# A four-layer kernel: the biases of a quantized feed-forward moved into TensorE, the opening of a mixture of experts reordered, and matrices loaded one stage ahead

## The edit

Layer 0: the first bias is added by TensorE. ScalarE lays a diagonal of 1/(the scale) per token, TensorE multiplies it by `b1` in fp32 and then accumulates the integer product on top, so Gelu reads PSUM with the scale; VectorE's scaling is gone. The second bias is added to x ahead, by GpSimd, and the output is added to x by VectorE; the copy of the turned input goes to ScalarE. Loops are unrolled.

```diff
 # layer-0 feed-forward, VectorE
-                if ahead >= 1:
-                    dve.wait_ge(ff.hr_rounded, b * TPB + TPB)
-                    scale_hidden(b + 1)
+            for b in range(B):
+                dve.wait_ge(ff.gelu_done, b * TPB + TPB)
+                ffn_quantize(dve, wscale, b, h, ha, hinv, hscale[:, b % 2], 1, hr, ff.h_chain, ff.hr_rounded)
+                if b + 2 < B:
+                    ffn_statistics(dve, sh, ff, b + 2)
+                if b:
+                    add_out(b - 1)
+                if b + 2 < B:
+                    ffn_quantize_x(dve, sh, ff, b + 2)
 # ScalarE
+            def lay_diagonal(b):
+                act.wait_ge(ff.back_ready, b + 1)
+                act.wait_ge(ff.h_ps, b * TPB)
+                for t in range(TPB):
+                    act.activation(diag[:, t], sh.ident[:], ACT.Copy, scale=ff.back[:, t:t + 1]).then_inc(ff.diag_ready, 1)
+            for b in range(B):
                 ffn_integers(act, ff, b, hr, hq, ff.hr_ready, ff.hq_ready)
+                if b + 1 < B:
+                    gelu(b + 1)
                 for t in range(TPB):
                     act.wait_ge(ff.hqT_ps, b * TPB + t + 1)
                     act.activation(hqT[:, t], hqT_p[t][:].bitcast(BF16), ACT.Copy).then_inc(ff.hqT_ready, 1)
+                if b + 2 < B:
+                    lay_diagonal(b + 2)
                     ffn_integers(act, ff, b + 2, xr, xq, ff.xr_ready, ff.xq_ready)
+                    keep_xqT(b + 2)
 # TensorE
+            def add_b1(b):
+                for t in range(TPB):
+                    pe.wait_ge(ff.diag_ready, b * TPB + t + 1)
+                    if b:
+                        pe.wait_ge(ff.gelu_done, (b - 1) * TPB + t + 1)
+                    for n in range(2):
+                        pe.matmul(h_p[t][:, n], diag[:, t], b1[:, n * 512:(n + 1) * 512], start=True, stop=False)
...
-                if ahead >= 2:
+                if b + 2 < B:
+                    add_b1(b + 2)
                     take_in(b + 2)
```

Layer 1: statistics, norms and transposes of the feed-forward go by four tiles, not eight, and its first products wait for two small inputs alone. The five matrices of layer-2 attention are loaded into the place of this stage's used-up weights while its batches run:

```diff
+            sp.wait_ge(merged, 8 + 4 * NCH)
+            for n, name in enumerate(("L2_wk", "L2_wv", "L2_wq", "L2_wg", "L2_wo")):
+                sp.dma_start(nx.w[:, n], d[name]).then_inc(nx.loaded, 16)
 # layer-2 attention, TensorE
-            pe.wait_ge(w_loaded, 16 * len(WEIGHTS))
+            pe.wait_ge(nx.loaded, 16 * 5)
```

Layer-2 attention also loads the weights of the shared expert and of expert 0 and splits them, half of one expert's weights per pair of batches:

```diff
+def high_early(act, ex, i):
+    s, cols = early_part(i)
+    act.wait_ge(ex.w_loaded, 16 * s + 16)
+    act.activation(ex.w_split[:, s, 0, cols], ex.w_stage[:, cols], ACT.Copy).then_inc(ex.w_high, 1)
+def low_early(dve, ex, i):
+    s, cols = early_part(i)
+    dve.wait_ge(ex.w_high, i + 1)
+    dve.tensor_tensor(ex.w_split[:, s, 1, cols], ex.w_stage[:, cols], ex.w_split[:, s, 0, cols].bitcast(F32), ALU.subtract)\
+       .then_inc(ex.w_low, 1)
```

Layer-2 experts: 9 own tiles come first and 7 last; the opening goes by groups of four tiles with the first two products between them; GpSimd splits an expert's input part and its output part apart, each once its slot part is free:

```diff
-        OWN, LAST = (7, 9) if gated else (0, 0)
+        OWN, LAST = 9, 7
 # GpSimd
             def split(s):
                 pool.wait_ge(w_loaded, 16 * s + 16)
...
+                    pool.wait_ge(in_ps, pool.value_load(in_ends[0:1, e:e + 1], min_val=N_IN * (OWN + 1), max_val=N_IN * (OWN + TILES)))
+                pool.tensor_copy(w_split[:, k, 0, 0:WIN], w_stage[:, 0:WIN]).then_inc(w_high, 1)
...
+                pool.tensor_copy(w_split[:, k, 0, WIN:W2], w_stage[:, WIN:W2]).then_inc(w_high, 1)
...
 # VectorE
+            masks()
+            gate(0)
+            low_xnT(3)
+            choose()
+            gate(1)
+            route()
+            low_hT(0)
 # TensorE
+            turn_tokens(0)
+            turn_tokens(1)
+            project_in(0)
+            turn_tokens(2)
+            router(0)
+            router(1)
+            turn_tokens(3)
+            router(2)
+            router(3)
+            project_in(1)
+            turn_h(0)
+            ranks()
```

More of the change, by code:

```diff
@@ L41 @@
 SLOTS3 = 4
+W2 = 2 * KD * I2 + -(-I2 // P) * D
+SLOTS2 = 2
 PAIR = 2 * TPB
@@ L725, in _, with add_bias, add_out @@
         def _(pool):
-            def batch(b, ahead):
+            def add_bias(b):
+                pool.tensor_tensor(tiles(x_batch(sh, b)), tiles(x_batch(sh, b)), over_tiles(b2[:]), ALU.add).then_inc(ff.x_done, 1)
+            add_bias(0)
+            ffn_take_in(pool, sh, ff, 1)
+            add_bias(1)
+            for b in range(B):
                 for t in range(TPB):
                     ffn_clamp(pool, ff, b, hr, t, ff.hr_rounded, ff.hr_ready)
-                if ahead >= 2:
+                if b + 2 < B:
                     ffn_take_in(pool, sh, ff, b + 2)
[L731 to L739, removed]
+                    add_bias(b + 2)
         @block.vector
         def _(dve):
[L743 to L758, removed]
-                if ahead >= 1:
-                    dve.wait_ge(ff.hr_rounded, b * TPB + TPB)
-                    scale_hidden(b + 1)
-                if ahead >= 2:
-                    ffn_statistics(dve, sh, ff, b + 2)
-                    ffn_quantize_x(dve, sh, ff, b + 2)
+            def add_out(b):
                 dve.wait_ge(ff.out_ps, b + 1)
@@ L788, in gelu @@
             def gelu(b):
                 for t in range(TPB):
-                    act.wait_ge(ff.h_scaled, b * TPB + t + 1)
-                    act.activation(h[:, t], h[:, t], ACT.Gelu).then_inc(ff.gelu_done, 1)
-            def batch(b, ahead):
+                    act.wait_ge(ff.h_ps, b * TPB + t + 1)
+                    if b:
+                        act.wait_ge(ff.hr_rounded, (b - 1) * TPB + t + 1)
+                    act.activation(h[:, t], h_p[t].rearrange("p a f -> p (a f)"), ACT.Gelu, scale=xscale[:, b % 2, t:t + 1])\
+                       .then_inc(ff.gelu_done, 1)
@@ L794, in batch @@
+            lay_diagonal(0)
+            keep_xqT(0)
+            gelu(0)
+            lay_diagonal(1)
+            ffn_integers(act, ff, 1, xr, xq, ff.xr_ready, ff.xq_ready)
+            keep_xqT(1)
+            for b in range(B):
                 ffn_integers(act, ff, b, hr, hq, ff.hr_ready, ff.hq_ready)
+                if b + 1 < B:
+                    gelu(b + 1)
                 for t in range(TPB):
@@ L819, in take_in @@
                 pe.wait_ge(ff.xqT_ready, b + 1)
-                pe.wait_ge(ff.h_scaled, b * TPB)
                 for t in range(TPB):
                     for n in range(2):
-                        ins = product(pe, h_p[t][n][:], [xqT[:, t, c * P:(c + 1) * P] for c in range(KD)],
-                                      [w1q[:, c, n * 512:(n + 1) * 512] for c in range(KD)])
+                        for c in range(KD):
+                            ins = pe.matmul(h_p[t][:, n], xqT[:, t, c * P:(c + 1) * P], w1q[:, c, n * 512:(n + 1) * 512],
+                                            start=False, stop=(c == KD - 1))
                     ins.then_inc(ff.h_ps, 1)
-            def batch(b, ahead):
+            pe.wait_ge(ff.w1_ready, 1)
+            for b in range(2):
+                add_b1(b)
+                take_in(b)
+            pe.wait_ge(ff.w2_ready, 1)
+            for b in range(B):
                 for t in range(TPB):
@@ L1379, in _, with stage_l12, l1_ffn @@
                 job(len(jobs) - TPB + t)
-def stage_l1_ffn(nc, sh, d):
+def stage_l12(nc, sh, d):
+    with ExitStack() as ctx:
+        nx = Shared()
+        nx.w = ctx.enter_context(nc.sbuf_tensor("e_w", [P, 5, KD, D], F32))
+        nx.loaded, = semaphores(nc, ctx, "e", "projections_loaded")
+        l1_ffn(nc, sh, d, nx)
+        stage_l2(nc, sh, d, nx)
+def l1_ffn(nc, sh, d, nx):
     with ExitStack() as ctx:
@@ L1428, in _ @@
         def _(sp):
+            for dst, name in GATES:
+                sp.dma_start(dst[:], d[name]).then_inc(g_loaded, 16)
             for dst, name in WEIGHTS:
@@ L1450, in statistics @@
             def statistics(g):
[L1451 to L1463 removed]
+                at = g % 2 * LN
@@ new lines, in statistics @@
+                for t in range(LN):
+                    ins = dve.bn_stats(sh.bn6[:, at + t, :], x_tile(sh, g * LN + t))
+                ins.then_inc(stats, 1)
+                dve.wait_ge(stats, 2 * g + 1)
+                for t in range(LN):
+                    ins = dve.bn_aggr(sh.mv[:, at + t, :], sh.bn6[:, at + t, :])
+                ins.then_inc(stats, 1)
+                dve.wait_ge(stats, 2 * g + 2)
+                dve.tensor_scalar(sh.var[:, at:at + LN], sh.mv[:, at:at + LN, 1], LN_EPS, None, ALU.add).then_inc(stats_ready, 1)
@@ new lines, in normalize, with keep_turned @@
+            def normalize(g):
+                at = g % 2 * LN
+                dve.wait_ge(rstd_ready, g + 1)
+                if g >= 2:
+                    dve.wait_ge(xnT_ps, (g - 1) * KD)
+                for t in range(LN):
+                    ins = dve.tensor_scalar(xn[:, at + t], x_tile(sh, g * LN + t), sh.mv[:, at + t, 0:1], sh.rstd[:, at + t:at + t + 1],
+                                            ALU.subtract, ALU.mult)
+                ins.then_inc(xn_ready, 1)
+            def keep_turned(g):
+                for c in range(KD):
```

(152 more changed lines are left out.)

508 lines of the change are left out of this document (192 added, 316 removed).

## What the kernel has to compute

```python
def bitlinear(x, W, b):                      # layer 0, twice, 256 -> 1024 -> 256
    w_scale = clip(mean(abs(W)), EPS)
    Wq = clip(round(W / w_scale), -1, 1) * w_scale
    x_scale = clip(max(abs(x), axis=-1), EPS)
    xq = clip(round(x * (127 / x_scale)), -128, 127) * (x_scale / 127)
    return xq @ Wq.T + b
# layer 0:  x + bitlinear(gelu(bitlinear(norm(x), W1, b1)), W2, b2)

# layer 1 feed-forward: gates from the tokens' mean, weights merged per batch
g = mean(relu(x @ gate_w1.T + gate_b1) @ gate_w2.T + gate_b2, over tokens)
mW1, mW2 = W1 + g . TW1, W2 + g . TW2        # then gelu(x @ mW1.T + mb1) @ mW2.T + mb2

# layer 2 attention: one head, softmax(q k') v, times sigmoid(x @ Wg + bg), @ Wo
# layer 2 experts: one shared, 7 routed, top 2 of each token, width 704
expert(h, g, u, d) = (silu(h @ g.T) * (h @ u.T)) @ d.T
probs = softmax(x @ wr.T + rb); scores, idx = top_k(probs, 2)
out = shared(x) + sum of weight_e * expert_e(x)
```

## The kernel as it stood

| | |
|---|---|
| median of 3 runs | 2408.55 us |
| the profiled execution | 2405.95 us, span 2404.2 us |
| TensorE busy | 2028.1 us (84%) |
| VectorE busy | 1509.7 us (63%) |
| ScalarE busy | 1113.8 us (46%) |
| GpSimd busy | 905.5 us (38%) |
| mean granted TensorE clock | 0.92 |
| granted clock in tenths, slices 1 to 10 of 40 | 9 9 9 9 9 7 7 6 7 9 |
| idle of TensorE before its experts' products (L140), ended by GpSimd's split (L1928) | 21.3 us |
| four scalings of a batch's hidden layer on VectorE (L751) | 2.73 us |
| copy of the turned input on VectorE (L745) | 0.42 us |
| two Gelus on ScalarE (L791) | 1.99 us |
| two turns of integers on ScalarE (L261); two copies to hqT (L797) | 2.27 us; 2.14 us |

### One profiled run, no edit

The page is one execution under the profiler, slowest core; times in us unless marked ns, Lnnn a source line. Parts: engine busy times, 40 slices in busy tenths (PEclk is TensorE's granted clock), DMA queues, the critical chain, the costliest instruction groups (busy, mean ns, idle before and its releaser), DMA issues. The chain is left out here.

```text
span 2404.2 us, 37425 instructions
## 1 busy us (share of the span) xinstructions
PE 2028.1 (84%) x12669; PEld 1710.4 (71%) x12676; DVE 1509.7 (63%) x3484; ACT 1113.8 (46%) x2445; POOL 905.5 (38%) x695
## 2 busy tenths in 40 slices
PE   5889855469999899999879988958997897996895
PEld 5788843257777677777658877757997897775784
DVE  6988878657888877777645115663443446665565
ACT  4777734446767677777511433312332232221442
POOL 5666523344454444545300000027224424211762
PEclk9999977679999999999989999958998998897898
DMA  5010000010000000000035001013222304310323
GB/s 186 14 60 15 6 1 0 23 63 5 10 5 10 23 5 10 5 10 1 1 126 196 0 15 38 9 75 121 73 76 106 108 26 118 128 48 35 100 86 145
DMA packets 52567, 125.21 MB, mean 52 GB/s; under 512 B 13028, under 2 KB 28525, under 8 KB 49078
## 3 DMA queue, kind: packets, MB, share of 16 engines
q1 hardware_dynamic: 35222, 95.02, 11.4%
q0 software_dynamic: 6816, 18.62, 2.4%
q10 hardware_dynamic: 10368, 9.44, 1.3%
HBM read 99.59 MB, written 23.48 MB: 51 GB/s over the span
## 5 line engine op out<-in xcount | busy, mean ns | idle before, releaser
L999 POOL TENSOR_TENSOR c_probs<-c_probs,c_rsums 128x1024 f32<-128x1024 f32 x128 | 242.3, 1894 | 259.4 <-DVE c_rsums L1085 259.4
L1089 DVE TENSOR_TENSOR c_probsT<-bank,c_probsT 128x1024 fp32r<-128x1024 f32 x128 | 156.0, 1219 | 137.9 <-ACT c_probsT L1205 137.7
L116 POOL TENSOR_TENSOR rstd<-var,minus_half 128x2 f32<-128x2 f32 (+2 forms) x44 | 39.0, 885 | 482.3 <-DVE var L104 482.3
L1200 ACT ACTIVATE c_probs<-bank,c_negmax 128x512 f32<-128x512 f32 x256 | 174.5, 685 | 45.1 <-DVE c_negmax L1081 44.4
L1205 ACT ACTIVATE c_probsT<-bank 128x1024 fp32r<-128x1024 f32 x128 | 131.4, 1026 | 83.0 <-PE bank L1339 83.0
L401 POOL TENSOR_TENSOR a_probs<-a_probs,a_rsums 128x1024 f32<-128x1024 f32 x64 | 121.8, 1904 | 116.6 <-DVE a_rsums L472 116.6
L1081 DVE TENSOR_REDUCE c_negmax<-bank 128x2 f32<-128x1024 f32 x128 | 156.0, 1218 | 3.3 <-PE bank L1330 1.4
L1339 PE MATMUL bank<-ident,c_probs 128*128 128x128 f32 x1024 | 136.5, 277 | 15.3 <-POOL c_probs L999 8.1
L1354 PE MATMUL bank<-c_probsT,c_v 128*128 128x256 f32 x1024 | 141.2, 291 | 9.7 <-DVE c_probsT L1089 3.9
L1354 PEld LDWEIGHTS bank<-c_probsT,c_v 128*128 128x128 f32 x1024 | 129.3, 193 | 20.2 <-issue 11.9
L1339 PEld LDWEIGHTS bank<-ident,c_probs 128*128 128x128 f32 x1024 | 114.2, 142 | 32.6 <-issue 20.0
(11 more groups left out here) (491 smaller groups left out, 6061.0 us busy)
## 6 DMA issues: line engine op xcount, KB each, us to landing
f_w_stage<-in_L_w SPq DMA_DIRECT2D x9, 2176.0 KB, 7.7
d_pieces<-in_L_tw SPq DMA_DIRECT2D x32, 512.0 KB, 4.6
h_w_stage<-in_L_w SPq DMA_DIRECT2D x8, 1024.0 KB, 6.8
x_sorted<-zero SPq DMA_DIRECT2D x1, 4864.0 KB, 21.1
y_sorted<-f_y ACTq DMA_DIRECT2D x38, 128.0 KB, 1.7
f_xs<-x_sorted ACTq DMA_DIRECT2D x34, 128.0 KB, 2.0
c_w_stage<-in_L_w SPq DMA_DIRECT2D x8, 512.0 KB, 4.4
c_ctxT<-in_ctxT SPq DMA_DIRECT2D x16, 256.0 KB, 2.8
```

Of the source, the lines that this page charges most:

```text
L999: pool.tensor_tensor(probs[:, U % NB], probs[:, U % NB], rsums[:, U % 4].unsqueeze(2).to_broadcast([P, 2, SK]), ALU.mult)\
L1089: dve.tensor_tensor(probsT[:, :, 1, U % TPB], turned_p, probsT[:, :, 0, U % TPB].bitcast(F32), ALU.subtract)\
L1200: act.activation(probs[:, U % NB, par], s_p[U % 2][:, par], ACT.Exp, bias=negmax[:, U % 4, par:par + 1], accum_out=sums[:, U % 4, par:par ...
```

## Timing with the edit

Faster: a run takes 2.5% less time than it did.

The changed kernel takes 2348.06 us, median of 4 runs (2343.25 to 2354.38); the kernel before took 2409.01 us in the same job. The ratio is 0.9747, 95% interval [0.9716, 0.9779]: 61 us faster, where 29 were forecast. The profiled execution of after is its slowest, 2354.38 us, so its span is only 51.5 us under that of before (2404.2).

The account below looks back on a forecast made before the run. The prediction took the kernel as a chain of stages run one after the other, so each stage's loss is the kernel's. Gains of 5 + 3 + 5 + 9 + 8 - 1 = 29 us gave 2380 us, range 2360 to 2397.

Parts of the forecast that it names:

- the four stages that were to gain: Layer-0 feed-forward 5 us, layer-1 feed-forward 3, layer-2 attention 5, layer-2 experts 9 for the opening and 8 for split weights.
- 8 of the 21.3 us: Layer-2 experts: TensorE's 21.3 us idle before split weights shrinks by some 8, expert 0 split early, others in two parts.
- the layer-0 loop: Layer-0 feed-forward: ScalarE's copy waits for TensorE's bias products, integers and Gelu behind it; 14 us per batch, 5 us gained.
- the price of the products: Layer-0 feed-forward: four fp32 matmuls of 512 columns cost TensorE 3.6 us per batch, about 7 at the low clock.
- the 13 us at the high clock: Layer-0 feed-forward: the new loop adds up to about 13 us per batch with the clock high, 17.5 with it low.
- The order of the experts' opening: Layer-2 experts: two more own tiles, 13 us of work, ahead of the routed ones, routing some 4 us later: minus 9.
- the routing 4 us later: Layer-2 experts' opening: the routing itself comes some 4 us later, behind tile 1.
- Layer-1 feed-forward, forecast 3 us: Start of layer-1 feed-forward: norms in fours instead of eights bring the first transposes 3 us forward, TensorE then nearly dense.
- Layer-2 attention, forecast 5 us: Start of layer-2 attention: with matrices loaded ahead TensorE needs just the context, minus 5 us; early weight splits lie in waits.
- two more barriers: Kernel as a whole: two added barriers cost 1 us, taken off the sum of gains.
- The rival by which the clock stays low in layer 0 and the waits for weights remain: Layer-0 batches take 17.5 us, 23 us lost, weight stalls remain: about 2415 us; slower was given 0.05.

## Afterwards

### Why the prediction was too small

The time forecast was 2380 us (2360 to 2397), the sum of gains 29 us; measured were 2348.06 us and 61. "Faster" was right, and so were three of the four stages that were to gain. The sum was wrong by half, in two terms above all.

**The main cause of the speed is that the experts' weights are split in two parts, each released on its own last read.** The forecast gave this 8 of the 21.3 us that TensorE waited for split weights. With the split put back in one piece the kernel took 2375.15 us, so it is worth 27.1 us. Two errors lie in that term.

- The waits vanished, they did not shrink. They came from short experts. The split weights lie in two slots, so GpSimd may refill a slot only when the expert two places back has done with it, and with a short expert in between TensorE stood waiting 13.38 us and 6.68 us for the new weights. The new split shortens what must be waited for (CAST and subtraction of the input part, 2.54 + 6.29 us, for 3.81 + 9.34 us of the whole) by 4.3 us. It also starts at the last input product of the slot's old owner, not at its last output product, by which the input part starts 16.0 and 9.1 us ahead of the output part in the two refills that had kept TensorE waiting. The prediction's 8 us is about what the shorter part alone takes off the two waits; it put no price on the earlier start. With the late start alone restored, the waits were 8.9 and 2.3 us, each 4.4 to 4.5 us less than before, and the kernel took 2365.46 us. So of the 27 us the shorter part gives 10 and the early start 17 (of 24.9 us by the length of the routed stretch, 9.6 and 15.3).
- A wait of this length costs more than itself, and the prediction had no term for that. Before, the granted clock was 0.68 in the 13.3 us wait and 0.55 in the next 5.7 us, near the 1.2 GHz level, and the first product behind it took 0.79 us against 0.49 us behind a short wait. Over the whole routed stretch TensorE was busy 257.85 us before and 250.50 us after for the same products, 7.4 us less. The Trainium skill, page "TensorE: Matmul & The Clock Gate", section "HAM oscillation — how this bites in real kernels", says that a long enough wait for data lets the engine fall back to its slower clock, so that the next burst starts cold. The traces here agree, with the 0.55.

**The second miss is the layer-0 loop.** In the new loop ScalarE's copy waits for TensorE's bias products, and its integers and Gelu wait behind the copy. The forecast added this up to 13 us per batch with the clock high and took 14, with falls of the clock, for a gain of 5 us in all. The mean period was 12.06 us (14.38 before), and with the old stage put back the kernel took 2364.99 us: a gain of 16.9 us. Two parts of the step held. The clock was mostly high but not always, 1.00 in three of the seven periods and 0.87 in four, and the price of the products was near (4.3 us per batch, 34.7 us over 8, against 3.6). What failed is the 13 us at the high clock. The three periods with the clock at 1.00 took 10.5, 10.6 and 11.3 us; 13.0 is what the four took in which it fell. In the two shortest, VectorE's reduction started without any wait: VectorE's own work (10.03 us busy of 10.60) was the limit there, and the loop of TensorE and ScalarE was not; in the third the reduction waited 0.78 us for Gelu. Where the clock fell, that loop was clearly the longer: the reduction waited 2.5 to 2.7 us in three of the four periods, and 7.75 us in the last, where VectorE had little else to do. With the four bias products left out the period was 10.31 us and the kernel took 2334.46 us, though the clock fell to 0.76 in the stage. So the products cost 1.75 us per batch in the mean: next to nothing where the clock stayed at 1.00, 2.7 us where it fell to 0.87.

**The order of the experts' opening.** The forecast: 13 us of own work more ahead of the routed tiles, the routing 4 us later, net 9. The first routed product came 4.6 us earlier in the stage. The routing came earlier, not later: the first scatter was issued 44.0 us into the stage, where it had been 47.1. A part of that isn't in the new order at all. In the old opening GpSimd split the shared expert's weights, and a small CAST on VectorE beside it took 8.52 us. After, with that split done in layer-2 attention, the same CAST takes 0.18 us. VectorE's timeline before, with GpSimd's beside it, then after:

```profile
1596.02 9.39 POOL L1928 TENSOR_TENSOR f_w_split<-f_w_stage,f_w_split 128x4352 fp32r<-128x4352 f32 x1
...
1596.32 0.69 DVE L1991 SCALAR_TENSOR_TENSOR f_xnT<-bank,f_xnT 128x512 fp32r<-128x512 f32 x1 [0.16 <-ACT f_xnT L2215]
1596.93 8.52 DVE L1997 CAST f_iota_t<-f_iota_i 128x38 f32<-128x38 int32 x1
```

```profile
1579.46 0.18 DVE L2076 CAST f_iota_t<-f_iota_i 128x38 f32<-128x38 int32 x1
```

The CAST ends (1605.45) when GpSimd's subtraction does (1605.41). The Trainium skill, page "GPSIMD Engine Reference", section "1. Specifications", says that GpSimd's SBUF interfaces are shared with VectorE and contended by certain forms of VectorE instruction. The two rows fit that; no run here takes the GpSimd work away alone, so it is not shown to be the cause.

The new layer-0 loop has the same pattern. In six batches a 128 x 2 TENSOR_SCALAR on VectorE takes 0.95 us and ends 0.03 us after GpSimd's clamp; in the old loop it took 0.17. From these two durations I estimate that it costs 0.8 us of the period in the batches in which VectorE is the limit:

```profile
397.96 2.48 POOL L255 TENSOR_SCALAR b_hr<-b_hr 128x1024 f32<-128x1024 f32 x2 [4.65 <-DVE b_hr L235]
399.52 0.95 DVE L106 TENSOR_SCALAR var<-mv 128x2 f32<-128x2 f32 x1
```

The two own tiles moved ahead are worth next to nothing: with 7 ahead and 9 behind the kernel took 2346.34 us, and its experts' stage was 3.1 us longer. Ahead, they shorten the wait for the first sorted rows from 20.1 to 7.1 us, but they do not bring the first routed product forward: it comes 96.7 us into the stage with 7 tiles ahead and 96.6 with 9, since in both TensorE waits for the rows that the routing has scattered. Behind, they had covered GpSimd's gathers of the routed results. GpSimd issues 32 of them, 1.26 us apart, 1929.19 to 1969.93 us, beginning 25 us after the last routed product. With two own tiles fewer beside them, VectorE waits for the last ones, as its rows at the end of the stage after show:

```profile
1961.46 1.67 DVE L2178 SCALAR_TENSOR_TENSOR X<-f_xn,f_rw,X 128x256 f32<-128x256 f32 x4 [3.27 <-DMA f_w_stage<-y_sorted,f_dest]
...
1971.83 1.67 DVE L2178 SCALAR_TENSOR_TENSOR X<-f_xn,f_rw,X 128x256 f32<-128x256 f32 x4 [6.65 <-DMA f_w_stage<-y_sorted,f_dest]
```

So the 13 us of this term were moved from one end of the stage to the other, and the gathers were the piece that the forecast left out. The opening and the end of the stage together gave 7.1 us against the 9 forecast: near in size, by another way.

**Layer-1 feed-forward, forecast 3 us, measured nothing.** The first transposes do come 2.9 us earlier. The stage is 0.9 us longer all the same. The merging of the weights, from its first product on TensorE to its last addition on VectorE, is fed by DMA (share 0.71 in both kernels). It takes 63.3 us where it took 60.3, and 61.5 to 62.9 in the five other traces of the changed stage. It starts 2.0 us earlier in the stage and doesn't end earlier. So the step that failed is that earlier transposes shorten the stage; why the merging is longer stays open.

**Layer-2 attention, forecast 5 us, measured 4.3.** This step held: TensorE's first product still waits for the context, but comes 3.3 us into the stage where it came 8.7, and the early splits of weights lie in idle time of ScalarE and VectorE.

**The sum.** By runs the split gives 27.1 us and layer 0 16.9; by the stages' lengths layer-2 attention gives 4.3 and the rest of the experts' stage 7.1 (34.7 less 27.6 in the routed stretch). That makes 55 of 61. The other 6 are within what the runs of one kernel differ by (11 us between the quickest and slowest of after); layer-0 attention, whose code is the same, differs by up to 5 us between traces. For the 1 us that the forecast took off for two more barriers there is no row, and no run sets it apart. The rival by which the clock stays low in layer 0 and the waits for weights remain fell on both counts.

### What to carry to other kernels

When a producer refills a slot for a consumer, ask what part the consumer needs first and which read is the last of that part: splitting the refill along that line shortened the exposed work by a third (13.2 to 8.9 us), and releasing it on its own last read was worth more still (17 us on top of 10). When a new loop is priced, add up the other engines' own work as well: here VectorE's set the period of the two shortest batches. Price an idle stretch of TensorE with the slow products behind it, here 7 us beside 20 of waiting. And before work is moved ahead to cover a wait, look at what the same work was covering where it stood.

### What the runs showed of the hardware that was not expected

- Two parts of equal total work on GpSimd cost nothing extra: 94.06 us busy in the routed stretch in two parts, 93.34 us in one, over seven experts.
- A 128 x 38 CAST on VectorE took 8.52 us beside a subtraction on GpSimd and 0.18 us without it. The operation just ahead, which reads PSUM and started at 1596.32 beside the same subtraction, took its usual 0.69 us. In the new layer-0 loop a 128 x 2 TENSOR_SCALAR took 0.95 us beside a clamp on GpSimd and 0.17 us without.
- More fp32 work on TensorE went with a higher granted clock: 0.88 with the bias products, 0.76 without, in the same stage. The stage without them was still the shorter, 100.6 us against 116.2.
- In one loop, batches with the granted clock at 1.00 took 10.5 to 11.3 us and batches at 0.87 took 13.0 us. TensorE was busy 9.8 us in each of the latter and at most 8.1 us in the former.
